# Cross-attention keys projected and split inside the first linear-attention block, and query preparation written as a pipeline

## The chip, the core and the metric

The kernel runs one pre-norm decoder layer on one core of a Trainium2 chip. The metric is the device time of one execution in microseconds (us); lower is better. The core has five engines that run side by side, each its own instructions in their written order: TensorE (PE, matmuls), VectorE (DVE), ScalarE (ACT), GpSimd (POOL) and SyncE (SP, which here issues DMAs). They wait for one another on semaphores. On-chip memory has 128 partitions.

## What is computed

The layer has a residual stream `x` of 2048 tokens by 256 features and a context of 1601 rows. Three sublayers follow one another, each behind a layer norm:

```python
x = x + linear_attention(layernorm(x))             # 16 heads, gated, in chunks
x = x + cross_attention(layernorm(x), ctx, ctx)    # 16 heads of 16 features
x = x + experts(layernorm(x))                      # 16 experts, the best 4 for each token
...
Q = (query @ W_q.T + b_q);  K = (key @ W_k.T + b_k);  V = (value @ W_v.T + b_v)
attn = softmax(Q K^T / sqrt(16));  out = attn V;  out @ W_o.T + b_o
```

Only the keys K and values V of the cross-attention depend on the context alone; the queries Q need the result of the linear attention.

## The kernel before

Tokens are taken in 4 blocks of 512 (`NB`, `BLK`), features in 2 halves of 128 (`KD`). The order of all work is written out by hand, engine by engine; the program is a row of blocks, and all engines meet at the end of each block.

**Linear attention** (lines 126 to 660). Its first part, which I call the prologue, takes token block 0: mean, variance, normalised `xa`, then `keys(0, f)` for four f, `key_maximum` on DVE and `exp_keys` on ACT. Then a loop over the 4 token blocks runs value rows, gate, queries and four chunks; in it POOL runs `padded_values(i)` and `rotated_keys(i+1)`. SP issues all loads of weights and inputs at the start.

**Preparation** (lines 681 to 867), between linear and cross-attention. A loop over 4 parts does two things at once. For a quarter of the context (416 rows, `KPART`) it projects keys, `kk` (PE L830, ACT L742), squares them (L743), sums the squares by head (PE L841), and on DVE splits each key into three bf16 parts `kp` that add up to it (L766 to L775), which SP stores to the DRAM tensor `k_parts`. For a block of 512 tokens it normalises `x`, projects queries `qq` (PE L847), splits them likewise into `qp` (L785 to L792), which go to `q_parts`, and sums squares by head (`q_len`, L794). Behind the loop DVE forms a bound for each query and head from the longest key, ACT turns all of them at once into `shift`, PE and DVE build the values `v_pad` (13 tiles), and SP loads the keys from `k_parts` into `k_op` (a part of `arena`): six DMAs of 16 partitions each, since products of parts are stacked along the partitions. Row 96 (`SHIFT`) of `k_op` holds the constant -1, which POOL writes (L727): one partition, 25,616 numbers.

**Cross-attention** (from line 868). A block that runs only if the flag `exact` is set comes first; in this trace it does nothing. Then SP loads the stacked queries `q_op` (in `q_room`) of token block 0 in four groups of 4 heads, six DMAs of parts and one row of shifts each (L1044, L1046), and PE runs scores and weighted sums; the experts follow.

SP has one DMA queue; what it issues is named in that order below.

## Time and profile before

| what | us |
|---|---|
| median of 3 runs (lowest, highest) | 1463.82 (1462.78, 1464.17) |
| the profiled execution, of which all rows below are | 1468.74 |
| its span, first to last instruction | 1467.1 |
| last write of the linear attention ends | 226.1 |
| first matmul of the scores starts | 367.49 |
| first matmul of the experts starts | 876.6 |

Rows of the trace give a start in us from the beginning of the span and a duration. From 226.1 to 367.5 lies the preparation with the load of the first queries, 141.4 us; nothing of the cross-attention runs in it.

### The profile page before, as it was taken

What the parts mean: (1) busy time and instruction counts of PE and PEld (TensorE: products, weight loads), DVE (VectorE), ACT (ScalarE), POOL (GpSimd) and SP (SyncE); (2) the same over time, 40 slices, a digit from 0 to 9 for tenths busy, and PEclk for the clock granted to TensorE, in tenths of its full rate; (3) what the DMA queues carried; (4) which work ended last, traced back from release to release, by engine and by line L of the source; (5) the groups of instructions that cost most, each with busy time, mean ns of one, the idle gap of its engine ahead of it and who ended that gap; (6) DMA issues with size and microseconds to landing.
All of it is one profiled execution on the core that took longest, in us unless ns stands there. A gap on an engine that the chain in (4) does not pass through costs nothing.

```text
span 1467.1 us, 30193 instructions
## 1 busy us (share of the span) xinstructions
PE 1303.0 (89%) x10944; PEld 859.2 (59%) x10944; DVE 472.2 (32%) x832; ACT 685.5 (47%) x1232; POOL 395.1 (27%) x385
## 2 busy tenths in 40 slices
PE   6899986770999999999998519999999999999995
PEld 2555652240333343343342319999999999999995
DVE  4677865760113234234234321111111111111111
ACT  2454341320999889889886003333333333333331
POOL 3122307000000113213212453333333333333331
PEclk9999997995999999999998559999999999999998
DMA  5000000258200010010002228365742452336223
GB/s 215 2 1 1 1 2 6 93 108 100 63 13 24 12 43 22 13 41 24 1 31 81 121 78 277 77 208 151 238 123 36 128 172 36 91 95 191 53 36 76
DMA packets 46542, 113.03 MB, mean 77 GB/s; under 512 B 9120, under 2 KB 32112, under 8 KB 39136
## 3 DMA queue, kind: packets, MB, share of 16 engines
q1 hardware_dynamic: 28096, 86.94, 18.7%
q0 software_dynamic: 18368, 24.98, 8.9%
q8 instruction: 58, 0.95, 0.3%
q14 instruction: 20, 0.16, 0.0%
HBM read 204.45 MB, written 23.00 MB: 155 GB/s over the span
## 4 chain that ended last, share of the span: by engine, by line
PE 69%; POOL 1%; DVE 1%; issue 1%; ACT 1%; DMA 1%; POOLq 0%; SPq 0%; DVEq 0%; ACTq 0%
PE psum L1621 19%; PE psum L1629 18%; PE psum L1483 13%; PE psum L1472 12%; PE psum L1497 1%; PE psum L1612 1%; POOL slot_rows L1136 1%; ACT pr L1197 1%; PE psum L1540 1%; PE psum L1514 1%; PE psum L1503 0%; PE psum L1509 0%; PE psum L1541 0%; DMA y_rows<-q_room,idx 0%; DVE rden L1233 0%
## 5 line engine op out<-in xcount | busy, mean ns | idle before, releaser
L1197 ACT ACTIVATE pr<-psum 128x1024 f32<-128x1024 f32 (+1 forms) x416 | 385.2, 1060 | 91.0 <-PE psum L1472 91.0
L1213 ACT ACTIVATE q_room<-psum,arena 128x128 f32<-128x128 f32 x632 | 180.7, 369 | 424.7 <-PE psum L1621 424.7
L1621 PEld LDWEIGHTS psum<-q_room,arena 128*128 128x128 f32 x2528 | 296.2, 193 | 5.8 <-DVE q_room L1430 1.0
L1621 PE MATMUL psum<-q_room,arena 128*128 128x128 f32 x2528 | 296.9, 276 | 1.2 <-DVE q_room L1430 1.2
L1629 PE MATMUL psum<-arena,q_room 128*128 128x256 f32 x1264 | 285.7, 379 | 0.0
L1472 PE MATMUL psum<-q_room,arena 97*32 97x512 bf16 (+1 forms) x3264 | 230.0, 388 | 39.2 <-DMA q_room<-shifts 39.2
L1629 PEld LDWEIGHTS psum<-arena,q_room 128*128 128x128 f32 x1264 | 234.1, 190 | 28.6
L1483 PE MATMUL psum<-pr,v_pad 128*32 128x512 f32 (+1 forms) x1664 | 230.7, 614 | 2.3 <-ACT pr L1197 1.6
L1472 PEld LDWEIGHTS psum<-q_room,arena 97*32 97x32 bf16 (+1 forms) x3264 | 97.5, 98 | 205.0 <-issue 160.2
L1156 POOL DMA_INDIRECT y_rows<-q_room,idx x79 | 126.3, 1598 | 300.1 <-DVE q_room L1439 252.1
L1437 DVE TENSOR_TENSOR yb<-psum,arena 128x256 f32<-128x256 f32 x79 | 33.6, 425 | 252.4 <-PE psum L1629 252.4
L1430 DVE COPY q_room<-psum 128x256 f32<-128x256 f32 x79 | 33.6, 425 | 239.7 <-PE psum L1612 239.7
L1148 POOL DMA_INDIRECT q_room<-xn_rows,idx x79 | 79.0, 1000 | 63.3 <-POOL idx L1144 61.8
L1136 POOL DMA_INDIRECT slot_rows<-entry,slot_i x64 | 63.9, 998 | 116.9 <-DVE slot_i L1343 98.6
L1483 PEld LDWEIGHTS psum<-pr,v_pad 128*32 128x32 f32 (+1 forms) x1664 | 39.4, 110 | 78.1 <-ACT pr L1197 69.1
L1116 POOL COPY ctx_t<-x_t 128x1024 f32 x4 | 4.2, 1038 | 250.7 <-DVE x_t L1250 250.7
L1612 PE MATMUL psum<-const,q_room 128*128 128x128 f32 x158 | 30.4, 275 | 34.1 <-DMA q_room<-xn_rows,idx 34.1
L1144 POOL COPY idx<-slots 128x1 uint32 x79 | 57.9, 732 | 4.9 <-issue 4.8
L209 POOL TENSOR_TENSOR kf<-ek,rope 128x512 f32<-128x512 f32 x16 | 20.3, 1270 | 132.1 <-ACT ek L260 132.1
L1233 DVE RECIPROCAL rden<-rden 128x512 f32<-128x512 f32 x16 | 53.6, 3353 | 0.6
L1227 DVE COPY osb<-psum 128x512 f32<-128x512 f32 x16 | 11.1, 692 | 110.5 <-PE psum L1483 110.5
L405 DVE TENSOR_TENSOR am<-psum,const 128x1024 f32<-128x1024 f32 x32 | 37.7, 1219 | 9.1 <-PE psum L559 9.1
(215 smaller groups left out, 1085.3 us busy)
## 6 DMA issues: line engine op xcount, KB each, us to landing
arena<-in_f_w_dram SPq DMA_DIRECT2D x81, 1028.0 KB
arena<-in_f_w_dram SPq DMA_DIRECT2D x81, 1024.0 KB
q_room<-q_parts SPq DMA_DIRECT2D x96, 64.0 KB
arena<-k_parts SPq DMA_DIRECT2D x6, 800.5 KB, 28.3
q_parts<-qp SPq DMA_DIRECT2D x12, 256.0 KB, 2.4
k_parts<-kp SPq DMA_DIRECT2D x12, 208.0 KB, 2.2
y_rows<-ctx_t POOLq DMA_DIRECT2D x4, 512.0 KB, 3.3
xn_rows<-ctx_t POOLq DMA_DIRECT2D x4, 512.0 KB, 3.2
```

What stands on the lines that cost most here:

```text
L1136: pool.indirect_dma_start(out=slot_rows, out_offset=bass.IndirectOffsetOnAxis(ap=slot_i[:, c, k:k + 1].bitcast(U32), axis=0), in_=entry[:, ...
L1144: pool.tensor_copy(idx[:, a:a + 1], slots[:, bass.ds(at, 1)].bitcast(U32)).then_inc(s_idx, 1)
L1148: pool.indirect_dma_start(out=xg[:, a % 4], out_offset=None, in_=xn_rows, in_offset=bass.IndirectOffsetOnAxis(ap=idx[:, a:a + 1], axis=0)) ...
L1156: pool.indirect_dma_start(out=y_rows, out_offset=bass.IndirectOffsetOnAxis(ap=idx[:, a:a + 1], axis=0), in_=yt[:, a % 2], in_offset=None, ...
L1197: act.activation(pr[0:rows, step % 3, 2 * e:2 * e + 2, :], psum[0:rows, b:b + 2, :], ACT.Exp).then_inc(s_ex, 1)
L1213: act.activation(hid[:, a, f, :], psum[:, 2 * a + b, (f % 4) * P:(f % 4 + 1) * P], ACT.Gelu, bias=w1[:, a, KD * F + f:KD * F + f + 1]).the ...
L1233: dve.reciprocal(rden[:], rden[:]).then_inc(s_rd, 1)
L1472: mm = pe.matmul(psum[r:r + part, 2 * (p % 3) + j, :], k_op[0:SHIFT + 1, h, kt * P + r:kt * P + r + part], q_op[0:SHIFT + 1, h, :], start= ...
L1483: mm = pe.matmul(psum[32 * j:32 * j + 32, 6, :], v_pad[0:rows, kt, 4 * g + j, :], pr[0:rows, (GR * i + n) % 3, j, :], start=kt == 0, stop= ...
L1612: mm = pe.transpose(psum[:, 6 + s % 2, k * P:(k + 1) * P], xg[:, s, k * P:(k + 1) * P], ident)
L1621: mm = pe.matmul(psum[:, 2 * a + b, (f % 4) * P:(f % 4 + 1) * P], w1[:, a, k * F + f * P:k * F + (f + 1) * P], xgt[:, a, k, :], start=k == ...
L1629: mm = pe.matmul(psum[:, 4 + a, 0:D], hid[:, a, f, :], w2[:, a, f, :], start=f == 0, stop=f == FF - 1)
```

## The change

The context's keys leave the preparation. Their loads (`ctx_t`, `x_wk`, `x_bk`) move ahead of most weights. In the prologue PE projects the four quarters between the `keys(0, f)` (`context_keys`) and sums their squares (`key_lengths`), ACT writes `kk` and squares, DVE takes the maximum (`longest_key`). POOL splits them (`key_parts`) behind each block's `padded_values`, and SP stores the parts. So the loads of `k_op` stand at the head of the preparation.

The constant row is written as a small tile, sent to DRAM in the linear attention and loaded into row 96 of `k_op` by one DMA.

The preparation is unrolled into a pipeline over token blocks: work of block b stands beside that of b-1, the values lie between, ACT writes `qq`, the shifts are made block by block, and SP loads the queries of block 0 inside the preparation, behind the stores of block 2.

```diff
+                sp.dma_start(a_wk[:], d["a_wk"]).then_inc(ld_wk, 16)
+                for dst, name in ((ctx_t, "ctx_t"), (x_wk, "x_wk"), (x_bk, "x_bk")):
+                    sp.dma_start(dst[:], d[name]).then_inc(ld_ctx, 16)
+                for dst, name in ((a_wv, "a_wv"), (a_wg1, "a_wg1"), (a_wq, "a_wq"), (a_wg2, "a_wg2"), (a_wo, "a_wo"), (a_nw, "a_nw")):
...
+                for dst, name in ((x_wv, "x_wv"), (x_wo, "x_wo"), (x_wq, "x_wq"), (x_bq, "x_bq"), (x_bo, "x_bo")):
...
+                sp.wait_ge(k_neg, 1)
+                sp.dma_start(n_dram.rearrange("(p n) -> p n", p=P), minus[:]).then_inc(k_out, 16)
+                for i in range(NB):
+                    sp.wait_ge(kp1, i + 1)
+                    sp.wait_ge(kp2, i + 1)
+                    for n in range(3):
+                        sp.dma_start(k_dram[n].rearrange("(t p) n -> p t n", p=P)[:, :, i * KPART:(i + 1) * KPART],
+                                     kp[:, n]).then_inc(k_out, 16)
...
+                def key_parts(i):
+                    own = kk[:, :, i * KPART:(i + 1) * KPART]
+                    pool.wait_ge(kk_in, KD * i + KD)
+                    if i > 0:
+                        pool.wait_ge(k_out, 16 + 48 * i)
+                    pool.tensor_copy(kp[:, 0], own).then_inc(kp0, 1)
+                    pool.wait_ge(kp0, i + 1)
+                    pool.tensor_tensor(own, own, kp[:, 0], ALU.subtract).then_inc(kr0, 1)
+                    pool.wait_ge(kr0, i + 1)
+                    pool.tensor_copy(kp[:, 1], own).then_inc(kp1, 1)
+                    pool.wait_ge(kp1, i + 1)
+                    pool.tensor_tensor(kp[:, 2], own, kp[:, 1], ALU.subtract).then_inc(kp2, 1)
...
+                pool.memset(minus[:], -1.0).then_inc(k_neg, 1)
...
                 for i in range(NB):
                     padded_values(i)
+                    key_parts(i)
                     if i + 1 < NB:
                         rotated_keys(i + 1)
...
+                def context_keys(i):
+                    for t in range(KD):
+                        act.wait_ge(kps, KD * i + t + 1)
+                        if i > 0 and t == 0:
+                            act.wait_ge(k_lps, i)
+                        act.activation(kk[:, t, i * KPART:(i + 1) * KPART], psum[:, 5 + t, 0:KPART], ACT.Identity,
+                                       bias=x_bk[:, t:t + 1]).then_inc(kk_in, 1)
+                        act.activation(k_sq[:, t], psum[:, 5 + t, 0:KPART], ACT.Square, bias=x_bk[:, t:t + 1]).then_inc(k_sqd, 1)
...
-                for f in range(FT):
-                    exp_keys(0, f)
+                act.wait_ge(ld_ctx, 16 * 3)
+                context_keys(0)
+                exp_keys(0, 0)
+                exp_keys(0, 1)
+                context_keys(1)
+                exp_keys(0, 2)
+                exp_keys(0, 3)
+                for i in range(2, NB):
+                    context_keys(i)
...
+                def longest_key(i):
+                    dve.wait_ge(k_lps, i + 1)
+                    dve.tensor_reduce(k_len4[:, i:i + 1], psum[0:H, 0, 0:KPART], AX_X, ALU.max).then_inc(k_lmax, 1)
...
                 for f in range(FT):
                     key_maximum(0, f)
+                for i in range(NB):
+                    longest_key(i)
...
+                def context_keys(i):
+                    for t in range(KD):
+                        if i > 0:
+                            pe.wait_ge(k_sqd, KD * (i - 1) + t + 1)
+                        for k in range(KD):
+                            mm = pe.matmul(psum[:, 5 + t, 0:KPART], x_wk[:, k, t * P:(t + 1) * P], ctx_t[:, k, i * KPART:(i + 1) * KPART],
+                                           start=k == 0, stop=k == KD - 1)
+                        mm.then_inc(kps, 1)
+                def key_lengths(i):
+                    pe.wait_ge(k_sqd, KD * i + KD)
+                    if i > 0:
+                        pe.wait_ge(k_lmax, i)
+                    for k in range(KD):
+                        mm = pe.matmul(psum[0:H, 0, 0:KPART], head_of[:, k, :], k_sq[:, k], start=k == 0, stop=k == KD - 1)
+                    mm.then_inc(k_lps, 1)
...
+                pe.wait_ge(ld_ctx, 16 * 3)
+                context_keys(0)
...
-                for f in range(FT):
-                    keys(0, f)
+                keys(0, 0)
+                keys(0, 1)
+                key_lengths(0)
+                context_keys(1)
+                keys(0, 2)
+                keys(0, 3)
+                key_lengths(1)
+                for i in range(2, NB):
+                    context_keys(i)
+                    key_lengths(i)
+                pe.wait_ge(ld_aw, 16 * 6)
+                pe.wait_ge(k_lmax, NB)
...
-                sp.dma_start(x_bv[:], d["x_bv"].partition_broadcast(P)).then_inc(ld_ctx, 16)
-                with sp.Fori(0, NB) as i:
-                    sp.wait_ge(kp2, i + 1)
-                    sp.wait_ge(kp1, i + 1)
...
-                sp.wait_ge(k_out, 16 * 12)
+                sp.dma_start(x_bv[:], d["x_bv"].partition_broadcast(P)).then_inc(ld_bv, 16)
+                sp.wait_ge(k_out, 16 + 16 * 3 * NB)
                 for r, n in enumerate(K_PART):
                     sp.dma_start(k_op[r * HD:(r + 1) * HD], k_dram[n].rearrange("(h j) n -> j h n", j=HD)[:, :, 0:KEYS]).then_inc(k_row, 16)
-                sp.wait_ge(s_shift, 1)
-                sp.dma_start(m_dram.rearrange("b h n -> h b n"), shift[:]).then_inc(s_mout, 16)
-                sp.wait_ge(s_mout, 16)
+                sp.dma_start(k_op[SHIFT:SHIFT + 1], n_dram[0:H * KEYS].rearrange("(o h n) -> o h n", o=1, h=H)).then_inc(k_row, 16)
+                for b in range(NB):
+                    sp.wait_ge(s_qp1, b + 1)
+                    sp.wait_ge(s_qp2, b + 1)
+                    for n in range(3):
+                        sp.dma_start(q_dram[n].rearrange("(t p) n -> p t n", p=P)[:, :, b * BLK:(b + 1) * BLK], qp[:, n]).then_inc(s_qout, 16)
+                    sp.wait_ge(s_shift, b + 1)
+                    sp.dma_start(m_dram[b], shift[:, b, :]).then_inc(s_mout, 16)
+                    if b == 2:
+                        sp.wait_ge(s_qout, 16 * 3 * 3)
+                        sp.wait_ge(s_mout, 16 * 3)
+                        for g in range(4):
+                            load_query_parts(sp, 0, g)
+                            load_query_shifts(sp, 0, g, s_qop[g])
+                sp.wait_ge(s_mout, 16 * NB)
                 sp.wait_ge(s_qout, 16 * 3 * NB)
...
-                pool.memset(k_op[SHIFT:SHIFT + 1], -1.0).then_inc(v_set, 1)
-                pool.wait_ge(v_set, 1)
                 pool.memset(v_pad[:], 1.0).then_inc(v_set, 1)
...
+                def shifts(b):
+                    act.wait_ge(s_btop, b + 1)
+                    act.activation(q_len[:, b, :], q_len[:, b, :], ACT.Ln).then_inc(s_lnb, 1)
+                    act.wait_ge(s_lnb, b + 1)
+                    act.activation(shift[:, b, :], q_len[:, b, :], ACT.Exp, scale=0.5).then_inc(s_shift, 1)
...
+                for b in range(NB):
+                    queries(b)
+                    if b + 1 < NB:
+                        squares(b + 1)
+                        deviations(b + 1)
+                    if b > 0:
+                        shifts(b - 1)
+                shifts(NB - 1)
...
+                def first_parts(b):
+                    dve.wait_ge(s_qq, KD * b + KD)
+                    if b > 0:
+                        dve.wait_ge(s_qout, 48 * b)
                     dve.tensor_copy(qp[:, 0], qq[:]).then_inc(s_qp0, 1)
...
+                def bounds(b):
+                    dve.wait_ge(s_qlp, b + 1)
+                    dve.tensor_scalar(q_len[:, b, :], psum[0:H, 6, :], k_len[:, 0:1], 1e-12, ALU.mult, ALU.add).then_inc(s_qlen, 1)
+                    dve.wait_ge(s_qlen, b + 1)
+                    dve.tensor_reduce(b_top[:, b:b + 1], q_len[:, b, :], AX_X, ALU.max).then_inc(s_btop, 1)
...
+                centred(0)
+                dve.wait_ge(ld_bv, 16)
+                dve.wait_ge(v_set, 1)
+                for b in range(NB):
+                    if b == 0:
+                        values(0)
+                    else:
+                        first_parts(b - 1)
+                    normalised(b)
+                    if b > 0:
+                        bounds(b - 1)
+                        other_parts(b - 1)
+                    values(3 * b + 1)
+                    values(3 * b + 2)
+                    if b + 1 < NB:
+                        centred(b + 1)
+                        values(3 * b + 3)
+                bounds(NB - 1)
+                dve.wait_ge(s_btop, NB)
...
+                first_parts(NB - 1)
+                other_parts(NB - 1)
+                values(KT - 1)
...
+                mean(0)
+                values(0)
+                for b in range(NB):
+                    variance(b)
+                    values(3 * b + 1)
+                    values(3 * b + 2)
+                    queries(b)
+                    if b + 1 < NB:
+                        mean(b + 1)
+                    lengths(b)
+                    values(3 * b + 3)
                 pe.wait_ge(s_bmax, 2)
...
-                load_queries(0, 0)
...
-                for g in range(1, 4):
-                    load_queries(0, g)
```

On PE, in the prologue, the program had stood as follows (xa are the normalised inputs, a_wk, a_wv and a_wg weights of the linear attention; the brackets are semaphores waited for):

```order
L498 MATMUL psum<-sq,const 128x512 [waits a_sq]
L498 MATMUL psum<-sq,const 128x512
L503 MATMUL psum<-xa,a_wk 128x512 [waits a_xn,set_up,ld_aw]
L503 MATMUL psum<-xa,a_wk 128x512 x7
L514 MATMUL psum<-a_wv,xa 128x256 [waits a_lnv,ld_x,a_wos]
L514 MATMUL psum<-a_wv,xa 128x256 x7
L521 MATMUL psum<-xa,a_wg 16x512 [waits a_vpl]
```

The same engine now, from the last two of the four `keys(0, f)` to the value rows (ctx_t and x_wk belong to the context's keys, xn holds their squares; k_sqd is ACT's squares, k_lmax DVE's maximum):

```order
L567 MATMUL psum<-xa,a_wk 128x512 x4
L682 MATMUL psum<-xn,const 16x416 [waits k_lmax,k_sqd]
L682 MATMUL psum<-xn,const 16x416
L673 MATMUL psum<-ctx_t,x_wk 128x416 [waits k_sqd]
L673 MATMUL psum<-ctx_t,x_wk 128x416
L673 MATMUL psum<-ctx_t,x_wk 128x416 [waits k_sqd]
L673 MATMUL psum<-ctx_t,x_wk 128x416
L682 MATMUL psum<-xn,const 16x416 [waits k_lmax,k_sqd]
L682 MATMUL psum<-xn,const 16x416
...
L682 MATMUL psum<-xn,const 16x416 [waits k_lmax,k_sqd]
L682 MATMUL psum<-xn,const 16x416
L578 MATMUL psum<-a_wv,xa 128x256 [waits ld_x,a_wos,a_lnv,k_lmax,ld_aw]
```

Between the keys and the value rows of block 0 there now stand matmuls that each wait for ACT or DVE, and the value rows wait for the last of them.

On SP's queue, in the preparation, the end of the program before (arena holds `k_op`, qp are the query parts):

```order
L716 DMA q_parts<-qp 128x2x512
L707 REGISTER_ALU
L707 COMPARE_AND_BRANCH
L719 DMA arena<-k_parts 16x16x1601 [waits k_out]
L719 DMA arena<-k_parts 16x16x1601 x5
L721 DMA shifts<-shift 16x4x512 [waits q_shift]
```

And now, from its beginning (minus_ones is the constant row):

```order
L801 DMA x_bv<-in_x_bv_dram 128x256
L804 DMA arena<-k_parts 16x16x1601 [waits k_out]
L804 DMA arena<-k_parts 16x16x1601 x5
L805 DMA arena<-minus_ones 1x25616
L810 DMA q_parts<-qp 128x2x512 [waits q_qp2,q_qp1]
L810 DMA q_parts<-qp 128x2x512 x2
L812 DMA shifts<-shift 16x512 [waits q_shift]
```

The six loads of keys, which were issued behind all stores of query parts, are issued ahead of them.

On DVE, the middle of the preparation now (block 1's first parts, then block 2's normalisation):

```order
L890 CAST qp<-qq 128x1024 [waits q_qout,q_qq]
L893 TENSOR_TENSOR qq<-qq,qp 128x1024 [waits q_qsq,q_qp0]
L884 TENSOR_TENSOR xn<-cent,rstd 128x1024 [waits q_qps,q_cent,q_rstd]
L903 TENSOR_SCALAR q_len<-psum,k_len 16x512 [waits q_qlp]
L905 TENSOR_REDUCE b_top<-q_len 16x1 [waits q_qlen]
L897 CAST qp<-qq 128x1024 [waits q_qr0]
L899 TENSOR_TENSOR qp<-qq,qp 128x1024 [waits q_qp1]
```

The first of them waits for q_qout, the landing of block 0's stores, since `qp` is one buffer; in the old loop the same wait stood at L785.

## Rows read from the trace of the kernel before

**Rows 1.** Waits from 240 to 380 us: who waited for whom, us in total, times, longest.

```profile
PE psum L1472 <- DMA q_room<-shifts: 39.2, 1, 39.2
```

**Rows 2.** SP's queue and PE around the end of the preparation: start, duration (us), instruction.

```profile
313.74 4.13 SPq L719 DMA_DIRECT2D arena<-k_parts  x6
320.02 0.33 SPq L721 DMA_DIRECT2D shifts<-shift  x1
...
362.69 2.82 SPq L1044 DMA_DIRECT2D q_room<-q_parts  x6
...
367.49 3.60 PE L1472 MATMUL psum<-q_room,arena 97*32 97x512 bf16 x32 [39.16 <-DMA q_room<-shifts]
...
377.72 0.28 SPq L1046 DMA_DIRECT2D q_room<-shifts  x1
```

**Rows 3.** DMA issues: count, KB each, median us from issue to landing.

```profile
arena<-k_parts SPq DMA_DIRECT2D x6, 800.5 KB, 28.3
q_parts<-qp SPq DMA_DIRECT2D x12, 256.0 KB, 2.4
...
ctx_t<-in_ctx_t_dram SPq DMA_DIRECT2D x1, 1664.0 KB, 13.6
...
shifts<-shift SPq DMA_DIRECT2D x1, 64.0 KB, 40.6
```

**Rows 4.** Stretches: us, busy by engine, then granted clock, DMA share, GB/s.

```profile
8.00:10.00 2.00, 2.00 (x3) 0.41 (x2) 0.00 (x0) 0.00 (x0) 0.00 (x0) 1.00 1.07 412
330.00:344.00 14.00, 0.00 (x0) 0.00 (x0) 0.00 (x0) 0.00 (x0) 0.00 (x0) 0.52 1.03 112
358.00:361.00 3.00, 0.00 (x0) 0.00 (x0) 0.00 (x0) 0.00 (x0) 0.00 (x0) 0.50 0.35 35
```

**Rows 5.** Timeline of the preparation's first pass (first and second part).

```profile
226.41 21.44 POOL L727 MEMSET arena<- 1x25616 bf16 x1 [42.94 <-POOLq L126]
...
237.86 10.44 DVE L766 CAST kp<-kk 128x832 bf16<-128x832 f32 x1 [3.09 <-ACT kk L742]
...
250.55 6.15 PE L847 MATMUL psum<-xn,x_wq 128*128 128x512 f32 x8 [10.26 <-DVE xn L771]
```

**Rows 6.** Timeline of the preparation's fourth pass.

```profile
293.75 1.98 PE L825 MATMUL psum<-x_t,const 128*128 x4
...
295.57 2.96 PE L830 MATMUL psum<-ctx_t,x_wk 128*128 x8
...
300.24 1.57 PE L841 MATMUL psum<-k_sq,const 128*16 128x416 f32 x4
...
301.66 1.23 DVE L771 TENSOR_TENSOR xn<-cent,rstd 128x1024 f32<-128x1024 f32 x1 [0.19 <-ACT rstd L747]
...
307.46 1.06 ACT L749 ACTIVATE q_sq<-qq 128x1024 f32<-128x1024 f32 x1 [5.84 <-DVE qq L781]
307.47 0.69 DVE L785 CAST qp<-qq 128x1024 bf16<-128x1024 f32 x1
...
308.62 1.23 DVE L788 TENSOR_TENSOR qq<-qq,qp 128x1024 f32<-128x1024 f32 x1 [0.46 <-ACT q_sq L749]
```

**Rows 7.** Timeline of the linear attention's prologue and start of block 0.

```profile
18.98 8.80 PE L503 MATMUL psum<-xa,a_wk 128*128 128x512 f32 x16 [2.79 <-DVE xa L357]
...
27.61 3.62 PE L514 MATMUL psum<-a_wv,xa 128*128 128x256 f32 x16
...
28.39 1.27 POOL L209 TENSOR_TENSOR kf<-ek,rope 128x512 f32<-128x512 f32 x1 [0.81 <-ACT ek L260]
...
28.79 0.89 DVE L367 TENSOR_TENSOR ngm<-nbm,ngm 128x1 f32<-128x1 f32 x1
...
36.91 1.21 DVE L351 TENSOR_TENSOR cent<-x_t,psum 128x1024 f32<-128x1024 f32 x1
```

**Rows 8.** Groups of the whole span: count, busy us and mean ns, idle before.

```profile
L1116 POOL COPY ctx_t<-x_t 128x1024 f32 x4 | 4.2, 1038 | 250.7 <-DVE x_t L1250 250.7
```

**Rows 9.** The chain that ended last, at the start of the scores.

```profile
365.56 1.80 DMA q_room<-shifts
```

More of the change, by code:

```diff
@@ L448, in _ @@
                 normalised(0)
[L449 removed]
+                dve.wait_ge(ld_aw, 16 * 6)
                 for k in range(KD):
@@ new lines, in queries @@
+                def queries(b):
+                    for t in range(KD):
+                        act.wait_ge(s_qps, KD * b + t + 1)
+                        if b > 0 and t == 0:
+                            act.wait_ge(s_qp2, b)
+                        act.activation(qq[:, t, :], psum[:, 2 + t, :], ACT.Identity, bias=q_bias[:, t:t + 1],
+                                       scale=float(HD) ** -0.5).then_inc(s_qq, 1)
+                    act.wait_ge(s_qq, KD * b + KD)
+                    if b > 0:
+                        act.wait_ge(s_qlp, b)
+                    act.activation(q_sq[:], qq[:], ACT.Square).then_inc(s_qsq, 1)
@@ L807, in _, with values @@
-                dve.wait_ge(v_set, 2)
-                for kt in range(KT):
+                def bounds(b):
[3 more added lines that the diff above has]
+                    dve.tensor_reduce(b_top[:, b:b + 1], q_len[:, b, :], AX_X, ALU.max).then_inc(s_btop, 1)
+                def values(kt):
                     rows = min(P, KEYS - kt * P)
@@ L883, in _ @@
                     sp.wait_ge(x_out, 16 * NB)
+                    for g in range(4):
+                        load_query_shifts(sp, 0, g, x_out)
+                    sp.wait_ge(x_out, 16 * NB + 16 * 4)
             @block.scalar
@@ L960, in decoder_layer @@
                 "sc", "ex", "pv", "os", "dn", "rd", "odd", "on", "wps", "x2"))
-            s_qop = [sem("b_qop_%d" % g) for g in range(4)]
             rconst = sbb("rconst", [P, NC * EXP + EXP + TILES + TT + 1])
```

213 lines of the change are left out of this document (90 added, 123 removed).

## The prediction

> **What bounds the kernel now.** I read the waits first, since they name the one place where the whole core stands still. PE waits 39.2 us, once, for the transfer of a row of shifts, before the scores begin [rows 1]. SP's queue tells why: the six loads of keys are issued at 313.74, behind the preparation's loop, the shifts at 320.02, and the next issue comes only at 362.69 [rows 2]. The shifts, 64 KB, take 40.6 us to land, while a store of 256 KB that has the queue to itself takes 2.4 [rows 3]. So what SP issues behind the key loads lands behind them. The stretches show the same from the side of the data: from 330 to 344 no engine works and the DMA engines are busy throughout at 112 GB/s; from 358 to 361 they are busy for 0.35 of 3 us, about 1 us [rows 4]. The key loads thus hold the queue from 313.74 to about 359.05: 45.3 us. In front of that lies a loop of four passes; the first is held up, with a DVE cast of 10.44 us beside a POOL fill of one partition of 21.44 us [rows 5]; a larger cast takes 0.69 [rows 6]. I use the whole stretch, 226.1 to 367.49, so these are not added again.
>
> **The change, part by part: the preparation.** It is now as long as the queue lets it be. SP sends x_bv and then the key loads, within 0.8 us of the start (an estimate: an issue costs 0.3 to 0.7 us [rows 2]). They need 45.3 us as before; nothing shown makes them shorter. Then comes the new constant row, 51.2 KB into one partition. The trace has no such load. Below: spread over 16 engines at 412 GB/s [rows 4], 0.1 us. Above: as a sixteenth of the 256 rows of one 800.5 KB load, on one engine; 96 rows per engine took 45.3 us, so 16 rows take 7.6. I take 1.9, one engine at a sixteenth of 412 GB/s, because the row is one contiguous run like those loads.
>
> The Trainium skill, "DMA: Bandwidth & Descriptors", section "Why a DMA increments its semaphore by 16 and not by 1", says that a transfer is split by its slowest dimension longer than one, and one row that software has not cut goes on one engine. No run here shows it; by it the row costs what I took, and without it 1.8 us less.
>
> Meanwhile the pipeline computes block 0 and most of block 1. It comes to DVE's first cast of block 1, which waits for block 0's stores. Those are issued about 33 us after the start (a block's chain from mean to squared queries takes 14.8 us, 293.75 to 308.52 [rows 6]; two of them, with the clock at its lower level in the first as in the first pass before, and some casts), but they land behind keys and constant row: 0.8 + 45.3 + 1.9, plus 3.4 for three stores (2.4 to land [rows 3], 1 for the data of the other two) = **51.4 us**. Behind the waiting cast stand, on DVE, normalisation of block 2, its centring of block 3 and the values; PE waits for the former, ACT for PE. The overlap of the pipeline with the key loads is spent here.
>
> From there, step by step: cast 0.69, subtraction 1.23, normalisation of block 2 1.23, with handovers 3.4 [rows 6]; its queries, on a PE that has idled, 6.15 as after the idle 10.26 in the first pass [rows 5], sum 9.6; then the chain of block 3, 14.8, sum 24.4; two shift passes of block 2 at 0.6 (half the columns of the 1.06 us square [rows 6]), sum 25.6; their store 2.4, sum 28.0. Now SP issues 24 loads of queries and 4 of shifts: between 12.4 (24 times 2.82/6, plus 4 times 0.28) and 15.3 (the old stretch from 362.69 to 378.0, four other loads in it) [rows 2]; I take 13.5, sum 41.5. Block 3's three stores and shifts stand behind them on SP, 1.9 to issue and 2.4 to land, sum 45.8; DVE's rest of block 3 and the flag end near 33 and are hidden under SP's issuing. The block's end to the next issue cost 2.1 (360.6 to 362.69), and the scores start at once, since their queries have landed: **47.9 us**. Together 99.3 against 141.4: **42.1 us less**. The wait for the first queries behind 362.69 (4.8 us), POOL's fill and the old passes are all in that difference.
>
> **The prologue.** PE gets 4 times 2.96 and 4 times 1.57 us of matmuls [rows 6], 18.1, all ahead of the value rows of block 0. The 2.79 us that PE idled before its keys [rows 7] take up the first of them: 15.3. The context must be there by then, at 16.2 (18.98 - 2.79). It took 13.6 us from issue to landing [rows 3] behind 5 MB of other loads; now 1.4 MB stand ahead of it, and 3.3 MB with the key weights need some 8 us at 412 GB/s [rows 4], so it is in time. New waits: `key_lengths` of quarters 1 to 3 wait for ACT's two passes (about 0.6 each and a handover) or for DVE, where the maxima of the four keys come first, and the value rows for the last maximum: 2 + 1.5 + 1.4 + 0.9, some 5.5. DVE's centring of block 1, at 36.91 before [rows 7], had about 2 us of slack behind PE's mean. So block 0 starts 15.3 + 5.5 - 2 = **19 us later**; without any of the waits 13, with all new matmuls at the lower clock 37. ACT's added passes lie inside these waits, and the new stores on SP delay nothing, since SP has nothing else to issue in this stage.
>
> **POOL in the linear attention.** Four times two casts (0.85, scaled from 1.04 for 1,024 columns [rows 8]) and two subtractions (2.06, from 1.27 for 512 [rows 7]): 5.8 us a block, in idle time of POOL, behind the padded values and ahead of rotated keys whose inputs come only with the chunks. But a DVE operation on a single column took 0.89 us and ended as POOL's product beside it did (28.39 + 1.27) [rows 7]: DVE waits for POOL there. The price lies between 0 and 4 times 5.8 = 23.3. I take **3 us**: behind the padded values DVE mostly reads PSUM and waits for ACT anyway.
>
> **Sum.** 42.1 - 19 - 3 = 20.1 us less. The profiled execution would go from 1468.74 to 1448.6 (1.6 us of it lie around the span of 1467.1); the median stands 4.9 lower and moves alike: 1463.82 - 20.1 = **1443.7**. Scores, weighted sums and experts keep their work and order.
>
> **Rivals.**
> - *The stores do not queue behind the keys.* Then block 1 goes on at about 37 us instead of 51.4: 14.4 less, **1429**. For it: the stores go another way, to DRAM. Against: the shifts went the same way and took 40.6 us [rows 3].
> - *The prologue runs at TensorE's lower clock.* Its new waits leave PE idle; before, 16 records of keys took 8.80 us [rows 7], where four of the same size take 1.98 in the fourth pass [rows 6], so part of them ran at the lower level, 1.2 GHz. If half of the 18.1 do so, 9 more: **1453**; all, 1462.
> - *POOL's splitting holds DVE up for its whole length.* 23.3 instead of 3: **1464**, no change. For it: the 10.44 us cast [rows 5] and the 0.89 us operation. Against: DVE has gaps there. The Trainium skill, "SBUF — State Buffer", section "SBUF: two separate sides", speaks against the change here: the shared pair of ports is an exclusive lock for a whole instruction, also against a DVE operation with two SBUF inputs. The rows agree with it, as above.
> - *The constant row goes in pieces*, each at the 1.80 us that a row of 4 KB needed [rows 9]: sixteen make 28.8 instead of 1.9, all of it ahead of block 0's stores: **1471**, slower than before. It decides from 22 us upward, where my gain is gone. Against: the 1.80 us is mostly a fixed time to land, which pieces in flight share.
>
> **How the numbers follow.** Forecast 0.70, rivals in this order 0.09, 0.11, 0.06 and 0.04. A measurement of this kernel can tell about 0.2%, 2.9 us, from no change. Faster: 0.70 + 0.09 + 0.11 = 0.90; same 0.06; slower 0.04. The range takes in the bounds of the row (2 less, 6 more), of the prologue's waits (6 less) and of the query loads (1 less, 2 more), some lock time (5 more), and the rival of the clock: 1430 to 1457; outside are the first, third and fourth rival, 0.19.
>
> **What would show it.** In the changed profile: the value rows of block 0 start near 48 us instead of 27.6; the linear attention ends near 248; the first key load is issued under 1 us later, and DMA is busy from there for about 47 us; DVE's first cast of block 1 waits long for the stores of query parts and starts about 51 us into the preparation; SP issues the query loads about 79 us into it; the scores start near 347, with no wait for the shifts. It is wrong if that cast does not wait for the stores, if the key loads take another time than 45 us at the head of the queue, or if the linear attention grows by more than 30 us.

## The result, and the profile after

The changed kernel takes **1440.71 us** (median of 4 runs, 1439.44 to 1442.07) where the kernel before took 1463.3 beside it: a ratio of 0.9847, 95% interval 0.983 to 0.9863. That is 22.6 us less; 20.1 were predicted, and 1443.7 as the time.

The profiled execution of the changed kernel has a span of 1437.5 us. I read it by three marks that both kernels have: where block 0's value rows begin, where the linear attention ends (the last addition to x_t), and where the scores begin.

| stage | before | after | difference | predicted |
|---|---|---|---|---|
| value rows of block 0 begin | 27.61 | 47.01 | +19.4 | +19 |
| from there to the end of the linear attention | 198.51 | 201.56 | +3.05 | +3 |
| preparation, to the first scores | 141.37 | 97.25 | -44.1 | -42.1 |
| from the first scores to the end of the span | 1099.6 | 1091.7 | -7.9 | 0 |

Together -29.6, the difference of the two spans. It is more than the 22.6 of the medians, since the profiled execution of the kernel before lay 5.4 us above its median and that of the changed kernel 1.3 below. The 19 us of the first line already take off 2 us of slack on DVE that lies behind this mark; for the mark itself the prediction named a start near 48. The last line was not foreseen; a second pair of profiles (below) leaves 3.0 of its 7.9 us.

**The prologue** on PE: start, duration, instruction, and in brackets the idle time before it and what ended it. Where [rows 7] had only keys (L503) and value rows (L514), four projections of context keys (L673) and four of lengths (L682) now stand between.

```profile
15.40 4.29 PE L673 MATMUL psum<-ctx_t,x_wk 128*128 128x416 f32 x8
...
23.05 1.57 PE L682 MATMUL psum<-xn,const 128*16 128x416 f32 x4
...
33.22 1.56 PE L682 MATMUL psum<-xn,const 128*16 128x416 f32 x4 [2.17 <-DVE k_len L497]
34.71 3.06 PE L673 MATMUL psum<-ctx_t,x_wk 128*128 128x416 f32 x8
38.96 1.57 PE L682 MATMUL psum<-xn,const 128*16 128x416 f32 x4 [1.20 <-ACT xn L358]
...
47.01 3.69 PE L578 MATMUL psum<-a_wv,xa 128*128 128x256 f32 x16 [0.72 <-issue]
```

The new matmuls are 13.5 and 6.3 us, 19.7 in all, and the four waits 2.17, 1.20, 1.20 (a second one like 38.96's) and 0.72, 5.3 in all. Against that PE no longer idles 2.79 us before its keys, and its old matmuls ran some 2.6 us faster in this execution: the keys took 2 times 3.60 us instead of 8.80, those of the variance 2.39 instead of 3.42.

**The preparation**, from the timelines of SP, DVE and PE; it begins at 248.57.

```profile
249.26 3.68 SPq L804 DMA_DIRECT2D arena<-k_parts  x6
252.99 0.36 SPq L805 DMA_DIRECT2D arena<-minus_ones  x1
...
279.55 1.42 SPq L810 DMA_DIRECT2D q_parts<-qp  x3
...
300.46 0.69 DVE L890 CAST qp<-qq 128x1024 bf16<-128x1024 f32 x1 [15.01 <-DMA q_parts<-qp]
...
303.61 5.97 PE L968 MATMUL psum<-xn,x_wq 128*128 128x512 f32 x8 [15.24 <-DVE xn L884]
...
327.11 2.70 SPq L767 DMA_DIRECT2D q_room<-q_parts  x6
...
339.58 1.46 SPq L810 DMA_DIRECT2D q_parts<-qp  x3
...
345.82 3.54 PE L1598 MATMUL psum<-q_room,arena 97*32 97x512 bf16 x32 [16.44 <-PEq L1004]
```

The key loads, which stood at 313.74 [rows 2], are issued 0.7 us after the start. Block 0's stores go out at 279.55, and DVE's cast of block 1 waits for them until 300.46, 51.9 us into the preparation; PE waits 15.24 us for the normalisation that stands behind this cast. The wait of the scores for the shifts, 39.2 us [rows 1], is gone: they wait 16.44 us for the stage to end. The stretches show what the stores waited for. A row gives the length, the busy time of PE, its weight loads, DVE, ACT and POOL with the count of instructions, then the granted clock (1.00 is 2.4 GHz, 0.50 is 1.2), the DMA engines' busy share and GB/s:

```profile
252.00:290.00 38.00, 29.00 (x76) 13.76 (x76) 16.60 (x27) 13.02 (x17) 2.52 (x1) 0.96 1.04 113
290.00:297.00 7.00, 0.00 (x0) 0.00 (x0) 0.00 (x0) 0.00 (x0) 0.00 (x0) 0.58 1.01 146
297.00:299.00 2.00, 0.00 (x0) 0.00 (x0) 0.00 (x0) 0.00 (x0) 0.00 (x0) 0.50 0.47 163
```

The DMA engines are busy throughout, up to 290 at 113 GB/s, as in [rows 4] (112); then the faster stores come through, and no engine computes.

**POOL beside DVE.** Of the groups of the whole span (count, busy us and mean ns), the first is of the kernel before, the others are of the changed one:

```profile
L390 DVE SCALAR_TENSOR_TENSOR eq<-eq,zz 128x512 f32<-128x512 f32 x16 | 10.9, 682 | 0.0
```

```profile
L448 DVE SCALAR_TENSOR_TENSOR eq<-eq,zz 128x512 f32<-128x512 f32 x16 | 15.8, 987 | 0.0
...
L259 POOL TENSOR_TENSOR kp<-kk,kp 128x832 bf16<-128x832 f32 x4 | 7.4, 1845 | 0.3
```

The same 16 operations take 4.9 us more, the longest of them 2.12 us, at 109.54, while POOL's subtraction L259 runs from 109.35 to 111.12.

### The profile page after: what moved, and what is told of

The parts are those of the page before. It is cut to its first block, busy times and chain, and to the rows that moved or that the text cites. A ratio compares the mean times of both kernels' runs of the same rounds, so it can differ in the third digit from the quotient of the medians.

```text
span 1437.5 us, 30064 instructions
## 1 busy us (share of the span) xinstructions
PE 1294.6 (90%) x10944; PEld 855.1 (59%) x10944; DVE 448.4 (31%) x812; ACT 692.2 (48%) x1246; POOL 393.4 (27%) x401
## 3 DMA queue, kind: packets, MB, share of 16 engines
q1 hardware_dynamic: 28290, 87.05, 19.1%
## 4 chain that ended last, share of the span: by engine, by line
PE 70%; POOL 1%; DVE 1%; issue 1%; ACT 1%; DMA 1%; POOLq 0%; DVEq 0%; ACTq 0%
PE psum L1747 20%; PE psum L1755 19%; PE psum L1609 13%; PE psum L1598 12%; PE psum L1623 1%; PE psum L1738 1%; POOL slot_rows L1262 1%; ACT pr L1323 1%; PE psum L1666 1%; PE psum L1640 1%; PE psum L1629 0%; PE psum L1635 0%; PE psum L1667 0%; DMA y_rows<-q_room,idx 0%; DVE rden L1359 0%
## 5 line engine op out<-in xcount | busy, mean ns | idle before, releaser
L1323 ACT ACTIVATE pr<-psum 128x1024 f32<-128x1024 f32 (+1 forms) x416 | 384.6, 1060 | 51.5 <-PE psum L1598 51.4
L1598 PE MATMUL psum<-q_room,arena 97*32 97x512 bf16 (+1 forms) x3264 | 223.0, 383 | 16.4 <-PEq L1004 16.4
L1609 PE MATMUL psum<-pr,v_pad 128*32 128x512 f32 (+1 forms) x1664 | 223.5, 604 | 2.4 <-ACT pr L1323 1.6
```

Source lines behind the costliest of these rows:

```text
L1323: act.activation(pr[0:rows, step % 3, 2 * e:2 * e + 2, :], psum[0:rows, b:b + 2, :], ACT.Exp).then_inc(s_ex, 1)
L1598: mm = pe.matmul(psum[r:r + part, 2 * (p % 3) + j, :], k_op[0:SHIFT + 1, h, kt * P + r:kt * P + r + part], q_op[0:SHIFT + 1, h, :], start= ...
L1609: mm = pe.matmul(psum[32 * j:32 * j + 32, 6, :], v_pad[0:rows, kt, 4 * g + j, :], pr[0:rows, (GR * i + n) % 3, j, :], start=kt == 0, stop= ...
```

## The experiments

In all of them "the preparation" runs from the last addition to x_t to the first scores.

### A buffer for each block's split queries

```
-            qp = sbk("qp", [P, 3, KD, BLK], BF16)
+            qp = sbk("qp", [P, NB, 3, KD, BLK], BF16)
...
-                    if b > 0:
-                        dve.wait_ge(s_qout, 48 * b)
```

> The changed kernel, but each of the four blocks has its own buffer for the split queries, so DVE's first cast of a block no longer waits for the stores of the block before. My theory (the cast of block 1 waited 15.0 us because block 0's stores lie behind the key loads, and everything on DVE, PE and ACT stood behind that wait): the wait is gone, the cast of block 1 starts near 285.4 instead of 300.46, block 2's stores are issued near 307, SP's query loads start near 312 instead of 327.11, the preparation takes 80 to 83 us instead of 97.3, and the time is 1440.7 - 15 to 17 = 1424 to 1426. Rival (the preparation is bound by the transfers anyway, so the wait only moves to SP, which waits for block 2's stores): the query loads still start near 327 and the time stays within 3 us of 1440.7.

1427.83 us, a ratio of 0.9768 (0.9747 to 0.9788) to the kernel before, about 13 us less than the changed kernel. Its timeline:

```profile
287.31 0.68 DVE L888 CAST qp<-qq 128x1024 bf16<-128x1024 f32 x1
...
312.60 2.69 SPq L767 DMA_DIRECT2D q_room<-q_parts  x6
...
331.42 3.60 PE L1596 MATMUL psum<-q_room,arena 97*32 97x512 bf16 x32 [15.92 <-PEq L1002]
```

The cast starts without a wait, 36.8 us into the preparation instead of 51.9, and the preparation takes 80.9 us instead of 97.25. So that one wait lay on the path with its whole 15.0 us; PE's matmuls behind it, 5.97 us at 303.61 in the changed kernel and 3.70 here, add a little. Not all of it arrived: the stretch from the first scores to the end took 1094.0 us here and 1091.7 in the changed kernel.

### Key loads on another queue

The loads and the constant row are issued by ACT, ahead of its first pass.

```
-                sp.wait_ge(k_out, 16 + 16 * 3 * NB)
-                for r, n in enumerate(K_PART):
-                    sp.dma_start(k_op[r * HD:(r + 1) * HD], ...).then_inc(k_row, 16)
-                sp.dma_start(k_op[SHIFT:SHIFT + 1], ...).then_inc(k_row, 16)
...
+                act.wait_ge(k_out, 16 + 16 * 3 * NB)
+                for r, n in enumerate(K_PART):
+                    act.dma_start(k_op[r * HD:(r + 1) * HD], ...).then_inc(k_row, 16)
+                act.dma_start(k_op[SHIFT:SHIFT + 1], ...).then_inc(k_row, 16)
```

> The changed kernel, but the six key loads and the constant row are issued from ACT's queue instead of SP's; the work is the same. It tells whether block 0's stores stood behind the key loads because both were issued by SP, or because the 16 DMA engines were busy whoever issues. Theory 'queue of one issuer': the stores land within 3 to 6 us, DVE's cast of block 1 waits under 3 us instead of 15.0, the preparation takes 82 to 86 us, 1425 to 1430. Theory 'engines': the wait stays between 10 and 16 us, 1437 to 1442. What I predicted does not tell the two apart; after the 40.6 us that the shifts took before, I give the first 0.6.

1441.6 us, no change. The DMA queues of its page now show the keys (4.97 MB) apart, in q10, and its timeline the same wait:

```profile
q10 hardware_dynamic: 1634, 4.97, 3.0%
```

```profile
302.13 0.69 DVE L890 CAST qp<-qq 128x1024 bf16<-128x1024 f32 x1 [14.67 <-DMA q_parts<-qp]
```

I gave the other outcome 0.6. My prediction had the key loads "hold the queue"; the number was right and the place was not. The stores wait for the DMA engines, and issuing from a second queue shortens the wait by 0.3 us.

### The price of a constant row

Three more rows, to partitions that nothing reads.

```
+                for n in range(3):
+                    sp.dma_start(k_op[SHIFT + 1 + n:SHIFT + 2 + n], n_dram[0:H * KEYS]...).then_inc(k_row, 16)
```

> The changed kernel with three more constant rows, to three partitions that nothing reads, behind the one it has. It prices a row: DVE's cast of block 1 waits for stores behind them and starts 51.9 us into the preparation. At 1.9 us each, as I took, it starts at 57.6; at 0.1 each at 52.2; at 7.6 each at 74.7; in pieces of 1.8 us (28.8 each) beyond 130.

The preparation begins at 251.17, and DVE's cast of block 1 is here:

```profile
308.81 0.69 DVE L892 CAST qp<-qq 128x1024 bf16<-128x1024 f32 x1 [20.73 <-DMA q_parts<-qp]
```

57.64 us into it, against 51.89 with one row: 5.75 us for three, **1.92 each**. The rivals of 0.1, 7.6 and 28.8 us are out. The Trainium skill, "DMA: Bandwidth & Descriptors", section "Why a DMA increments its semaphore by 16 and not by 1", says that software can split one contiguous row so that it spreads over the engines. Here it was not split: the DMA packets of this trace show each row as one packet of 51,232 bytes, and the three added ones follow one another at 1.89 us each, as on one engine.

This prices a further row, not the first. In the changed kernel the first row's packet took 3.78 us, from 294.18 to 297.96, and the last packets of keys, on other engines, ended only at 296.86; so it ran in part beside them. What it adds by itself was not measured.

### The constant row alone, in the kernel before

```
+                sp.dma_start(k_op[SHIFT:SHIFT + 1], n_dram[0:H * KEYS]...).then_inc(k_row, 16)
...
-                pool.memset(k_op[SHIFT:SHIFT + 1], -1.0).then_inc(v_set, 1)
-                pool.wait_ge(v_set, 1)
```

> The kernel before with one part of the change alone: the constant row of the keys comes by a transfer behind the six key loads, from a DRAM row that POOL fills at the start, and POOL's fill of one partition (21.44 us) is gone. My theory (that fill held DVE's casts of 10.44 and 3.92 us, where others take 0.6): both casts take 0.6 us, the first pass shortens by 10 to 13 us, the row adds 0 to 2 us in front of the shifts, and the time is 1463.3 - 8 to 13 = 1450 to 1455. Rival (the first pass waits for other loads or for the clock anyway): the casts shrink but the scores start within 3 us of 367.5, 1460 to 1465. If the row went in pieces: 22 us or more longer behind the key loads.

1454.49 us, a ratio of 0.9932 (0.9906 to 0.9958): 9.3 us less. The preparation takes 130.4 us instead of 141.4, and the scores start at 356.37, so the rival falls. The first of the two casts took 10.44 us [rows 5] beside the fill of one partition, and ended 0.45 us after it. The second took 3.92, but beside POOL's next fill, that of the padded values:

```profile
247.91 5.97 POOL L729 MEMSET v_pad<- 128x6656 f32 x1
...
250.41 3.92 DVE L773 CAST kp<-kk 128x832 bf16<-128x832 f32 x1
```

Here that fill comes first, at 226.23, and no fill stands beside the casts:

```profile
237.21 0.59 DVE L772 CAST kp<-kk 128x832 bf16<-128x832 f32 x1 [2.73 <-ACT kk L748]
...
240.34 0.58 DVE L779 CAST kp<-kk 128x832 bf16<-128x832 f32 x1
```

The fill of one partition thus held DVE, itself and by pushing the second fill onto the second cast, and taking it away is worth 9.3 us. In the changed kernel that gain lies inside the shorter preparation; the rest comes from its other parts together (the keys' work moved away, their loads ahead, the pipeline), which were not tried alone.

### Splitting on POOL, moved to the last block

```
                 for i in range(NB):
                     padded_values(i)
-                    key_parts(i)
                     if i + 1 < NB:
                         rotated_keys(i + 1)
+                for i in range(NB):
+                    key_parts(i)
```

> The changed kernel, but POOL splits all four quarters of the keys at the end of its part of the linear attention, in the fourth block, instead of one quarter in each. It prices what the splitting costs the other engines. From value rows to value rows, blocks 0, 1 and 2 took 49.88, 49.66 and 51.88 us, and 50.67, 48.21 and 48.22 in the kernel before. My theory (POOL's operations hold some of DVE's up, 3 us in all): blocks 1 and 2 go back to 48.2, the fourth block gets longer by 0 to 3 us, DVE's 16 scalar_tensor_tensor operations lose their 1.8 to 2.1 us cases in blocks 0 to 2, and the time falls by 0 to 4 us, 1437 to 1441. Rival (POOL holds DVE for its whole 21.9 us): the fourth block gets 15 us longer and the others 4 to 5 us shorter each.

1443.86 us, 3 more than the changed kernel; from value rows to the end of the linear attention 201.76 us against 201.56. The value rows of the four blocks:

```profile
49.13 3.69 PE L579 MATMUL psum<-a_wv,xa 128*128 128x256 f32 x16 [0.72 <-issue]
...
98.26 3.72 PE L579 MATMUL psum<-a_wv,xa 128*128 128x256 f32 x16
...
146.47 3.72 PE L579 MATMUL psum<-a_wv,xa 128*128 128x256 f32 x16
...
194.68 3.72 PE L579 MATMUL psum<-a_wv,xa 128*128 128x256 f32 x16
```

Blocks 1 and 2 take 48.21 us each, as in the kernel before; the fourth goes from 50.14 to 56.21. So the price moves with the work: blocks 1 and 2 give back 5.1 us, and the fourth pays 6.1. Of these, 1.7 belong to the clock: PE's last projection took 5.40 us here and 3.70 in the changed kernel's profile. The price is some 3 to 6 us for 21.9 us of splitting, and this place brings no gain. That the fourth would pay at most 3 was wrong; that it would pay 15 too.

### Another order in the prologue

PE projects quarter 2 ahead of the lengths of quarter 1 and quarter 3 ahead of those of quarter 2; DVE takes the first longest key behind two key maxima.

```
+                context_keys(2)
                 key_lengths(1)
-                for i in range(2, NB):
-                    context_keys(i)
-                    key_lengths(i)
+                context_keys(3)
+                key_lengths(2)
+                key_lengths(3)
```

> The changed kernel with another order in the prologue alone: PE projects the keys of quarter 2 before the lengths of quarter 1 and those of quarter 3 before the lengths of quarter 2, and DVE takes the longest key of quarter 0 behind two key maxima instead of four. It prices the waits of the prologue, which I put at 5.5 of its 19 us; the rows of the changed kernel show 2.17, 1.20, 1.20 and 0.72. My theory: three of these go, value rows of block 0 start 3 to 4.5 us earlier (42.5 to 44 instead of 47.01), and the time falls by as much, 1436 to 1438. Rival (matmuls, not waits, set the prologue, or another wait comes in): they start within 1 us of 47.0 and the time stays.

1442.66 us, no gain that the times show. The waits in its timeline:

```profile
39.03 3.06 PE L675 MATMUL psum<-ctx_t,x_wk 128*128 128x416 f32 x8 [1.26 <-ACT xn L358]
...
45.84 1.57 PE L684 MATMUL psum<-xn,const 128*16 128x416 f32 x4 [2.25 <-ACT xn L358]
48.13 3.69 PE L580 MATMUL psum<-a_wv,xa 128*128 128x256 f32 x16 [0.72 <-issue]
```

The 2.17 us for DVE went, but ACT's two passes of a quarter, which share one buffer with the lengths, took their place: 4.2 us of waits instead of 5.3. From PE's first matmul, whose start depends on when x_t lands (8.01 here, 6.89 in the changed kernel), to the value rows it is 40.1 us in both. That equality is chance: the matmuls of the variance took 3.78 us here (at 14.33) and 2.39 in the changed kernel (at 13.21), at different clocks. In the changed kernel's second profile they took 3.78 as well, and there it is 41.1. So the order brings about 1 us, as the waits say, and not the 3 to 4.5 that I expected. A miss: I took the waits one by one, not the engine that stands behind them.

### A better version, and what it ran into

With a buffer for each block, DVE's last operation of the preparation stands at 319.42, 68.9 us into it. SP ends the stage: behind the 24 query loads it issues block 3's stores and, at 326.63, its shifts. Two more edits follow from the rows: POOL's fill of the padded values waits for two small DVE operations that stood 5.64 and 5.22 us beside it (248.90 and 249.32 in the changed kernel), and only a quarter of block 0's query loads stays in the preparation; the others go to the head of the next stage.

```profile
248.87 5.65 POOL L824 MEMSET v_pad<- 128x6656 f32 x1 [35.55 <-POOLq L141]
...
248.90 5.64 DVE L915 TENSOR_SCALAR q_bias<-x_bq 128x2 f32<-128x2 f32 x1 [0.34 <-PEq L141]
```

```
+                pool.wait_ge(k_lmax, NB + 1)
                 pool.memset(v_pad[:], 1.0).then_inc(v_set, 1)
...
-                    if b == 2:
-                        sp.wait_ge(s_qout, 16 * 3 * 3)
+                    if b == 1:
+                        sp.wait_ge(s_qout, 16 * 3 * 2)
...
-                        for g in range(4):
-                            load_query_parts(sp, 0, g)
+                        load_query_parts(sp, 0, 0)
```

> The changed kernel with three edits: a buffer of split queries for each block; POOL's fill of the padded values waits until DVE's two small operations at the start of the preparation (2 and 4 columns, 5.64 and 5.22 us beside that fill) are done; and only the first quarter of block 0's query loads is issued in the preparation, right behind the stores of block 1, the other three at the start of the next stage. My theory: the two small operations take under 0.5 us together, so that the pipeline runs 5 us earlier; the end is set by block 3's chain and its stores; the scores start some 67 to 70 us into the preparation instead of 97.3, and the time is 1411 to 1415. Rival (the other quarters' loads and the next stage's own first loads now stand in front of the scores, or the fill holds up another DVE operation as long): the scores start only 75 to 80 us into it, 1420 to 1424.

1422.1 us (ratio 0.9726, 0.9708 to 0.9743). The preparation took 68.6 us, as expected; PE's query matmuls of block 3 start 48.5 us into it instead of 53.8 with the buffers alone, so the pipeline runs 5.3 us earlier. But the rest took 1099.7 us instead of 1091.7. Its timeline and two of its stretches show where:

```profile
330.35 0.36 SPq L1177 DMA_DIRECT2D keys<-in_f_keys_dram  x1
...
334.09 0.30 DVE L1501 CAST ctx_t<-rconst 128x257 uint32<-128x257 f32 x1 [13.60 <-DMA rconst<-in_rconst_dram]
...
334.72 1.03 PE L1681 MATMUL psum<-ksq,ones 128*128 128x16 f32 x4 [2.96 <-DVE rt L1504]
```

```profile
331.45:334.72 3.27, 0.31 (x4) 0.00 (x1) 0.57 (x4) 1.02 (x2) 0.00 (x0) 0.96 0.21 38
334.72:341.89 7.17, 7.17 (x54) 2.85 (x58) 0.17 (x1) 3.63 (x4) 0.00 (x0) 0.54 0.20 73
```

The routing constants now stood behind 21 loads on SP. PE's program has one small matmul on them among the first scores, so PE stood still for 2.96 us, and after that its granted clock was at the lower level, 1.2 GHz, for most of 7 us (0.54 in the mean).

With the new prologue order as well, and nothing done about this:

> The kernel with a buffer of split queries for each block, the later fill and the query loads cut in two, and the new order of the prologue, all together. If the gains add: 1411 to 1415 less 3 to 4.5, that is 1407 to 1411. If the second edit only moves a wait into the linear attention: no better than without it.

1419.91 us (ratio 0.9692, 0.967 to 0.9714): 2.2 less than without the order, which the two intervals do not tell apart, and not the 1407 to 1411 of added gains. Then the constants were put first:

```
                 sp.dma_start(rconst[:], d["rconst"]).then_inc(l_r, 16)
+                for g in range(1, 4):
+                    load_query_parts(sp, 0, g)
+                    load_query_shifts(sp, 0, g, s_qop[g])
```

> The kernel with all edits together, but the three quarters of query loads moved behind the four small loads of routing constants in the next stage. In the version without this move the scores start 68.6 us into the preparation, as expected, but SP issued the routing constants only at 330.35, behind the query loads; PE, whose program has a small matmul on those constants after six steps of scores, stood still for 2.96 us and then ran at half the clock for some 6 us, and the first quarter of the scores took 30.9 us instead of 24.2 to 25.8. My theory: with the constants first it takes 24 to 26 us again, the stretch from the first scores to the end falls from 1099.7 to 1091.7 to 1095, and the time from 1419.9 to 1411.5 to 1415.5. Rival (the loss is the short rest before the scores, after which the clock falls once more): the dip stays and the time stays within 2 us of 1419.9.

**1413.53 us**, a ratio of 0.9664 (0.9649 to 0.9679) to the kernel before, 27 us less than the changed kernel. The scores start at 321.04, the same 68.6 us into the preparation, the rest takes 1091.8 us, and the matmul on the constants finds them there:

```profile
333.17 0.62 PE L1684 MATMUL psum<-ksq,ones 128*128 128x16 f32 x4
```

Over the 7.17 us from 336.31, the same distance behind PE's first score as above, the granted clock is 1.00. Only the order of SP's loads differs from the run before, so the loss lies in the late constants: 7.9 us in these profiles and 6.4 in the medians. Up to 3 of the 7.9 can be the difference of single executions shown below.

### Both kernels profiled once more

> The kernel before, profiled once more, unchanged. In the first profile its stretch from the first scores to the end took 1099.6 us, 7.9 us more than in the changed kernel, and its time lay 4.9 us above the median; 4.9 us of it arise between the last query load and the first weight load (113.1 us against 108.2), where the granted clock was 0.74 for 20 us. If that was this one execution, the stretch takes 1094 to 1096 here. If the change itself shortens the later stages, it takes 1099 to 1100 again.

> The changed kernel, profiled once more, unchanged. The stretch from the first scores to the end took 1091.7 us in its first profile and 1091.7 to 1094.8 in its variants. If the difference to the kernel before is that of single executions, it lies between 1091.5 and 1095 again, and the distance to the kernel before in the same job is under 4 us.

From the first scores to the end: 1094.45 us in the kernel before, 1091.44 in the changed one. The stretch in which the first profile of the kernel before lost most, and the same stretch of the second:

```profile
767.49:787.49 20.00, 20.00 (x201) 8.38 (x204) 8.61 (x26) 14.52 (x17) 0.00 (x0) 0.74 0.00 1
```

```profile
767.15:787.15 20.00, 19.96 (x264) 7.47 (x262) 11.12 (x37) 19.17 (x22) 0.00 (x0) 1.00 0.01 2
```

PE was busy in both, but with 201 against 264 recorded matmuls, at a granted clock of 0.74 against 1.00. So 4.9 of the 7.9 us belong to single executions. The second pair also repeats the other stages: scores 20.5 us earlier (367.15 and 346.66), the end of the linear attention 23.1 us later, the preparation 43.6 shorter. The remaining 3.0 us are lost in the kernel before in the scores: 1.3 from the first scores to the issue of the first query loads behind block 0's first quarter (25.5 against 24.2 us), and 1.5 more up to 207 us. Three variants of the changed kernel lose them too (a buffer for each block, the splitting moved, the other prologue order: 1094.0 to 1094.8 us), two do not (keys on ACT's queue, four rows: 1091.7 and 1091.8). So it is not shown that the change saves them; what decides it was not tried.

## Why the prediction was right, point by point

- **The key loads and the stores behind them** (51.4 predicted, 51.9 measured). Right in size: the cast waits for block 0's stores, and they land when the keys have. The parts are less exact than their sum: the packets of keys ran from 250.39 to 296.86, 46.5 us where 45.3 were taken, and the constant row, added as if behind them, ran in part beside them. Wrong in place: not SP's queue but the DMA engines, since loads from another queue hold them up as long. The first rival, stores that do not queue behind the keys, is out. Why these loads move only 113 GB/s, where 412 were reached in the prologue [rows 4], was taken as given and not tried.
- **The constant row** (1.9 predicted). Measured 1.92 for each further row; the first alone was not measured. The value taken from one engine at a sixteenth of the rate held (51.2 KB at a sixteenth of 412 GB/s make 2.0, not 1.9), and with it the fourth rival fell.
- **From the cast to the scores** (47.9 predicted, 45.35 measured). Query loads begin at 78.5 (79 predicted) and take 12.4 us, where I took 13.5. With 26.6 us instead of 28.0 from the cast to these loads, that is the 2 us by which the preparation came out shorter.
- **The prologue** (19 predicted, 19.4 measured, 19.1 in the second pair). Matmuls 19.7 (18.1 predicted), waits 5.3 (5.5; the four waits named add up to 5.8). That the total fits is partly luck. The prediction took off 2 us of slack here, and that slack lies behind the mark: DVE's centring of block 1 moved from 36.91 to 54.47, 17.6 us, the value rows 19.4. In its place PE's old matmuls ran 2.6 us faster. One of the four projections took 4.29 us, the others 3.06, near the 2.96 of [rows 6]: beyond that one the rival of the lower clock did not happen here.
- **POOL's splitting** (3 predicted, 3.05 measured, 4.0 in the second pair, bounds 0 and 23.3). The mechanism was the one named, operations of DVE held up beside POOL; that it came to 3 was a choice within wide bounds, not a derivation. And 3.05 hides two other things: the slack just named, and the clock of PE's last projection, which took 5.40 us in the kernel before and 3.70 in the changed one, in the second pair the other way round. With it at the same clock the stage grew by 4.8 us in the first pair and by 2.3 in the second. The third rival, 23.3, is out: a fourth block that takes all the splitting grows by 6.1 us.
- **What stays as it was** (0 predicted, about 3 less measured). In the second pair the scores come 20.5 us earlier, where 20.1 were predicted, and the rest is 3.0 shorter: 23.5 together, near the 22.6 of the medians. Whether those 3.0 come from the change stays open, as three variants of the changed kernel have the longer stretch.

A point that I missed in the forecast, though it cost nothing here: POOL's fill of the padded values (5.65 us) holds DVE's first small operations, and the pipeline starts 5 us late. The wait for the stores covered it; with that wait gone, the later fill brought the pipeline forward by 5.3 us.

## What to carry to other kernels

A large load that is issued early does not become free: whatever needs the DMA engines behind it lands when it has landed, whichever of the two queues tried here issues it, so give the producers enough buffers to go on. Loads that one instruction needs early in a stage go ahead of larger ones that are needed later, since a short stop of PE can be paid again at the lower clock. It need not be: the same wait of 2.17 us in the prologue was followed by a matmul of lengths in 1.56 us in the changed kernel and in 2.89 with a buffer for each block, at a granted clock of 1.00 and 0.79 over the next 8 us. When a stage downstream seems faster though nothing in it changed, profile both kernels once more before explaining it.

## What the runs showed of the hardware

- Two hardware queues did not share the DMA engines from the start. Three stores, issued on SP's queue (q1) from 281.56 on, 31 us into six key loads on ACT's queue (q10), moved no packet up to 292; then the two came side by side. The table of queues with the keys on ACT's queue, from 281.6 to 292 and from 293 to 296:

```profile
q10 hardware_dynamic: 399, 1.20, 103.1%
```

```profile
q10 hardware_dynamic: 93, 0.29, 61.5%
q1 hardware_dynamic: 112, 0.11, 41.9%
```

The Trainium skill, "DMA: Bandwidth & Descriptors", section "Queues, rings and completion order", says that an engine takes turns between queues, packet by packet; by that the stores would have begun at once, which this run does not show, and why they began late stays open. Their landing does not decide it (19.5 us after the issue at the longest, 19.9 with both on one queue): from 281.5 on 591 packets of the keys' queue and 848 of SP's were still to move, so by an estimate from these counts the stores would have ended last in turns, too. Its section "Issuing engines are not separate DMA queues" says that transfers of different issuers run on the same engines; the run agrees.
- A POOL fill, which reads nothing, holds a DVE operation on two columns for its whole 5.64 us; with the fill moved behind it, the operation takes 0.17 us. A DVE subtraction with one operand in PSUM ran beside the same fill in its usual 1.22 us (253.23 in the first of the better versions):

```profile
251.17 0.17 DVE L913 TENSOR_SCALAR q_bias<-x_bq 128x2 f32<-128x2 f32 x1 [0.34 <-PEq L141]
...
251.79 5.64 POOL L824 MEMSET v_pad<- 128x6656 f32 x1 [37.91 <-DVE k_len L914]
253.23 1.22 DVE L876 TENSOR_TENSOR cent<-x_t,psum 128x1024 f32<-128x1024 f32 x1 [1.50 <-PE psum L951]
```
